# Moving two elementwise steps of a routed mixture of experts between engines: the gate's product to VectorE, the lower expert's weighted bias to ScalarE

**Trace summary.** How to read it: one execution, slowest core, us unless ns; L and a number is a source line. 1 busy time by engine, 2 the same in 40 slices (tenths; PEclk the granted TensorE clock), 3 DMA queues, 4 the chain that set the end, 5 groups by cost and what they waited for, 6 DMA issues and landing times.

```text
span 403.2 us, 11427 instructions
## 1 busy us (share of the span) xinstructions
PE 357.8 (89%) x3213; PEld 338.7 (84%) x3213; DVE 296.0 (73%) x1358; ACT 261.4 (65%) x818; POOL 255.3 (63%) x375
## 2 busy tenths in 40 slices
PE   5898999999999999973979999999999899999950
PEld 5787888888888888863979999999899898999940
DVE  5456888888899999875607778776967686777850
ACT  7647888888888877653136666666576566766730
POOL 6312257776677777657605777767877676777770
PEclk9579999999999999995799999999999999999985
DMA  6244357588997987869577989988898898899000
GB/s 186 78 159 134 128 156 129 170 193 235 191 223 216 222 185 214 202 125 328 209 232 236 273 246 275 283 268 272 270 272 271 245 277 275 254 272 291 3 2 0
DMA packets 64589, 82.66 MB, mean 205 GB/s; under 512 B 7784, under 2 KB 48304, under 8 KB 64528
## 3 DMA queue, kind: packets, MB, share of 16 engines
q1 hardware_dynamic: 57520, 64.09, 58.2%
q0 software_dynamic: 7008, 17.84, 13.2%
HBM read 53.68 MB, written 29.07 MB: 205 GB/s over the span
## 4 chain that ended last, share of the span: by engine, by line
PE 74%; ACT 6%; DMA 6%; issue 5%; DVE 3%; POOL 1%; SPq 1%; POOLq 0%; DVEq 0%; ACTq 0%
PE bank L587 17%; PE bank L596 16%; DMA blk<-region 5%; PE bank L404 5%; PE bank L436 4%; PE bank L421 4%; PE bank L476 4%; PE bank L477 4%; PE bank L500 4%; PE bank L447 3%; ACT xhat L624 3%; PE bank L409 3%; PE bank L580 3%; PE bank L467 3%; PE bank L461 2%
## 5 line engine op out<-in xcount | busy, mean ns | idle before, releaser
L1227 POOL DMA_INDIRECT out<-o_b,blk x91 | 91.8, 1008 | 36.5 <-issue 31.6
L780 ACT ACTIVATE g<-bank,rec 128x128 f32<-128x128 f32 x364 | 103.3, 375 | 1.6 <-PE bank L596 1.6
L587 PE MATMUL bank<-ht,rec 128*128 128x128 f32 x728 | 96.6, 276 | 2.4 <-ACT g L780 1.4
L596 PE MATMUL bank<-w2t,g 128*128 (+1 forms) x728 | 96.1, 275 | 0.2 <-DVE y_b L1090 0.2
L587 PEld LDWEIGHTS bank<-ht,rec 128*128 128x128 f32 x728 | 88.4, 192 | 3.2 <-issue 2.0
L596 PEld LDWEIGHTS bank<-w2t,g 128*128 128x128 f32 x728 | 88.5, 192 | 0.4 <-issue 0.4
L1140 POOL DMA_INDIRECT region<-rows,slots x64 | 69.0, 1078 | 18.5 <-issue 15.9
L773 ACT ACTIVATE ht<-bank 128x128 f32<-128x128 f32 x91 | 25.2, 277 | 72.8 <-PE bank L580 72.8
L1085 DVE SCALAR_TENSOR_TENSOR y_b<-bank,blk,u_b 128x128 f32<-128x128 f32 x91 | 31.8, 350 | 39.7 <-DVE u_b L1074 23.5
L1218 POOL TENSOR_TENSOR f_b<-y_b,blk 128x128 f32<-128x128 f32 x91 | 42.2, 463 | 23.4 <-DVE y_b L1090 20.8
L1074 DVE TENSOR_SCALAR u_b<-b_rows,blk 128x128 f32 (+1 forms) x91 | 44.8, 493 | 11.2 <-issue 6.3
(11 more groups left out here) (169 smaller groups left out, 656.0 us busy)
## 6 DMA issues: line engine op xcount, KB each, us to landing
rec<-records SPq DMA_DIRECT2D x91, 258.0 KB, 4.2
blk<-region SPq DMA_DIRECT2D x91, 194.0 KB, 3.8
records<-w1b SPq DMA_DIRECT2D x56, 129.0 KB
x_in<-in_L_attn_out SPq DMA_DIRECT2D x16, 256.0 KB, 5.5
rows<-gate_rows_dram SPq DMA_DIRECT2D x16, 256.0 KB, 14.2
region<-blank SPq DMA_DIRECT2D x15, 194.0 KB
w_raw<-in_L_ffn_w SPq DMA_DIRECT2D x8, 256.0 KB, 4.4
out<-o_b,blk POOLq DMA_INDIRECT x91
```

The costliest lines, as they stand in the source:

```text
L587: last = mm(bank[1 + i % 2][:, j * P:(j + 1) * P], rec[:, i % CR, column(j):column(j) + P], ht[:, i % 2, :], start=True, stop=True)
L596: last = mm(bank[3 + i % 2][:, (j // 2) * P:(j // 2 + 1) * P], g[:, i % 2, j, :], w, start=(j % 2 == 0), stop=(j % 2 == 1))
L780: activation(g[:, i % 2, j, :], bank[1 + i % 2][:, j * P:(j + 1) * P], ACT.Gelu, bias=rec[:, i % CR, bias(j):bias(j) + 1]).then_inc(g_read ...
L1227: nc.gpsimd.indirect_dma_start(out_rows, bass.IndirectOffsetOnAxis(blk[:, i % BR, TOKEN:TOKEN + 1].bitcast(U32), 0), o_b[:, i % OR, :], No ...
```

**Starting point.**

| what | value |
| --- | --- |
| time, median of 3 runs (lowest to highest) | 402.93 us (402.64 to 404.11) |
| the profiled execution's own time / its span | 405.25 us / 403.2 us |
| busy in the span: TensorE, VectorE, ScalarE, GpSimd | 357.8, 296.0, 261.4, 255.3 us |
| the gate's product on GpSimd (L1218), x91 | 42.2 us, 463 ns each |
| PA x lower bias on VectorE (L1074), x91 | 44.8 us, 493 ns each |
| PB x upper bias (L1078), lower and upper add (L1085, L1090), x91 each | 351, 350, 344 ns each |
| residual's add on VectorE (L1096), x91 | 281 ns each |
| ScalarE's copy of the turned input (L773), x91 | 277 ns each |
| indirect store's issue on GpSimd (L1227), x91 | 91.8 us, 1008 ns each |

**Task.**

```python
def _moe_forward(hidden_states, router_w, w1, b1, w2, b2):
    ...
    logits = jnp.einsum('th,eh->te', x, router_w)
    topk_logits, topk_idx = jax.lax.top_k(logits, K)          # K = 2 of E = 8
    probs = jax.nn.softmax(topk_logits, axis=-1)
    ...                                                       # combine: probs at the two experts, else 0
    hmid = jnp.einsum('th,efh->etf', x, w1) + b1[:, None, :]
    hmid = jax.nn.gelu(hmid, approximate=False)
    y = jnp.einsum('etf,ehf->eth', hmid, w2) + b2[:, None, :]
    out = jnp.einsum('eth,te->th', y, combine)
...
x = x + ga * _L0_attn_ref(h, ...)
h = _layernorm(x, axis=-1) * (1 + cb) + sb
x = x + gb * _L0_ffn_ref(h, ...)
```

**Change tried.** The gate's product is computed by VectorE in place of GpSimd, which is left with the stores. PA x lower bias is computed by ScalarE, two blocks ahead, in a ring of four buffers in place of two; ScalarE therefore reads the lower expert's number from the table for blocks 28 and later, and VectorE reads the upper's alone. VectorE's order in a block becomes: lower add, residual's add of the block before, upper add, upper bias of the block after, gate. The count of bias steps is split into two semaphores.

```diff
--- before.py
+++ after.py
@@ -160,12 +160,12 @@
         table_u = sb("table_u", [32, P], U32)
         tails = sb("tails", [P, NP], U32)
 
-        BR, CR, OR = 16, 12, 4
+        BR, CR, OR, UB = 16, 12, 4, 4
         blk = sb("blk", [P, BR, ROW])
         rec = sb("rec", [P, CR, RECORD])
         ht = sb("ht", [P, 2, P])
         g = sb("g", [P, 2, 4, P])
-        u_b = sb("u_b", [P, 2, P])
+        u_b = sb("u_b", [P, UB, P])
         y_b = sb("y_b", [P, 2, P])
         f_b = sb("f_b", [P, 2, P])
         o_b = sb("o_b", [P, OR, P])
@@ -262,7 +262,8 @@
         mid_made = sem("mid_made")
         g_ready = sem("g_ready")
         y_made = sem("y_made")
-        u_ready = sem("u_ready")
+        b_lower_ready = sem("lower_bias_ready")
+        b_upper_ready = sem("both_biases_ready")
         y_step = sem("y_step")
         f_gated = sem("f_gated")
         o_ready = sem("o_ready")
@@ -780,14 +781,28 @@
                         activation(g[:, i % 2, j, :], bank[1 + i % 2][:, j * P:(j + 1) * P], ACT.Gelu,
                                    bias=rec[:, i % CR, bias(j):bias(j) + 1]).then_inc(g_ready, 1)
 
+                def bias_lower(i, e):
+                    act.wait_ge(blk_loaded[i % BR], 16 * (i // BR + 1))
+                    wait(act, y_step, 2 * (i - UB) + 1)
+                    activation(u_b[:, i % UB, :], b2_rows[:, bass.ds(e, 1), :].rearrange("p a d -> p (a d)"), ACT.Copy,
+                               scale=blk[:, i % BR, PA:PA + 1]).then_inc(b_lower_ready, 1)
+
                 for i in range(3):
                     turned_block(i)
                 hidden(0)
+                act.wait_ge(b2_loaded, 16)
+                bias_lower(0, PAIRS[0][0])
+                bias_lower(1, PAIRS[1][0])
                 for i in range(BLOCKS):
+                    j = i + 2
+                    if j >= NP and j % 4 == 0 and j < BLOCKS:
+                        lower = load(ENGINE.Activation, table_u[2:3, j - NP:min(j + 4, BLOCKS) - NP], E - 1)
                     if i + 3 < BLOCKS:
                         turned_block(i + 3)
                     if i + 1 < BLOCKS:
                         hidden(i + 1)
+                    if j < BLOCKS:
+                        bias_lower(j, PAIRS[j][0] if j < NP else lower[j % 4])
 
             @block.vector
             def _(dve):
@@ -1069,27 +1084,28 @@
                 def of_pair(e):
                     return b2_rows[:, bass.ds(e, 1), :].rearrange("p a d -> p (a d)")
 
-                def bias_lower(i, e):
-                    dve.wait_ge(blk_loaded[i % BR], 16 * (i // BR + 1))
-                    ts(u_b[:, i % 2, :], of_pair(e), blk[:, i % BR, PA:PA + 1], None, ALU.mult).then_inc(u_ready, 1)
-
                 def bias_upper(i, e):
-                    dve.wait_ge(u_ready, 2 * i + 1)
-                    stt(out=u_b[:, i % 2, :], in0=of_pair(e), scalar=blk[:, i % BR, PB:PB + 1], in1=u_b[:, i % 2, :],
-                        op0=ALU.mult, op1=ALU.add).then_inc(u_ready, 1)
+                    dve.wait_ge(b_lower_ready, i + 1)
+                    stt(out=u_b[:, i % UB, :], in0=of_pair(e), scalar=blk[:, i % BR, PB:PB + 1], in1=u_b[:, i % UB, :],
+                        op0=ALU.mult, op1=ALU.add).then_inc(b_upper_ready, 1)
 
                 def add_lower(i):
-                    dve.wait_ge(u_ready, 2 * i + 2)
+                    dve.wait_ge(b_upper_ready, i + 1)
                     dve.wait_ge(y_made, i + 1)
                     wait(dve, f_gated, i - 1)
                     stt(out=y_b[:, i % 2, :], in0=bank[3 + i % 2][:, 0:P], scalar=blk[:, i % BR, PA:PA + 1],
-                        in1=u_b[:, i % 2, :], op0=ALU.mult, op1=ALU.add).then_inc(y_step, 1)
+                        in1=u_b[:, i % UB, :], op0=ALU.mult, op1=ALU.add).then_inc(y_step, 1)
 
                 def add_upper(i):
                     dve.wait_ge(y_step, 2 * i + 1)
                     stt(out=y_b[:, i % 2, :], in0=bank[3 + i % 2][:, P:2 * P], scalar=blk[:, i % BR, PB:PB + 1],
                         in1=y_b[:, i % 2, :], op0=ALU.mult, op1=ALU.add).then_inc(y_step, 1)
 
+                def gate(i):
+                    dve.wait_ge(y_step, 2 * i + 2)
+                    wait(dve, o_ready, i - 1)
+                    tt(f_b[:, i % 2, :], y_b[:, i % 2, :], blk[:, i % BR, GATE:GATE + P], ALU.mult).then_inc(f_gated, 1)
+
                 def finish(i):
                     dve.wait_ge(f_gated, i + 1)
                     wait(dve, stored[i % OR], 16 * (i // OR))
@@ -1097,26 +1113,24 @@
 
                 dve.wait_ge(table_ready, 1)
                 dve.wait_ge(b2_loaded, 16)
-                pairs = []
+                uppers = []
                 for i in range(-1, BLOCKS + 1):
                     if i % 4 == 3 and i + 1 < NP:
-                        pairs = PAIRS[i + 1:i + 5]
+                        uppers = [b for _, b in PAIRS[i + 1:i + 5]]
                     elif i % 4 == 3 and i + 1 < BLOCKS:
                         n = min(4, BLOCKS - i - 1)
-                        lower = load(ENGINE.DVE, table_u[2:3, i + 1 - NP:i + 1 - NP + n], E - 1)
-                        upper = load(ENGINE.DVE, table_u[3:4, i + 1 - NP:i + 1 - NP + n], E - 1)
-                        pairs = list(zip(lower, upper))
+                        uppers = load(ENGINE.DVE, table_u[3:4, i + 1 - NP:i + 1 - NP + n], E - 1)
                     later, now = 0 <= i + 1 < BLOCKS, 0 <= i < BLOCKS
-                    if later:
-                        bias_lower(i + 1, pairs[(i + 1) % 4][0])
                     if now:
                         add_lower(i)
-                    if later:
-                        bias_upper(i + 1, pairs[(i + 1) % 4][1])
+                    if i >= 1:
+                        finish(i - 1)
                     if now:
                         add_upper(i)
-                    if i >= 1:
-                        finish(i - 1)
+                    if later:
+                        bias_upper(i + 1, uppers[(i + 1) % 4])
+                    if now:
+                        gate(i)
 
             @block.gpsimd
             def _(pool):
@@ -1212,12 +1226,6 @@
                     if b is not None:
                         name_tokens(b)
 
-                def gate(i):
-                    pool.wait_ge(y_step, 2 * i + 2)
-                    wait(pool, o_ready, i - 1)
-                    nc.gpsimd.tensor_tensor(f_b[:, i % 2, :], y_b[:, i % 2, :], blk[:, i % BR, GATE:GATE + P],
-                                            ALU.mult).then_inc(f_gated, 1)
-
                 def store(i):
                     pool.wait_ge(o_ready, i + 1)
                     if i == NP:
@@ -1228,11 +1236,8 @@
                         out_rows, bass.IndirectOffsetOnAxis(blk[:, i % BR, TOKEN:TOKEN + 1].bitcast(U32), 0),
                         o_b[:, i % OR, :], None, bounds_check=TOKENS - 1, oob_is_err=False).then_inc(stored[i % OR], 16)
 
-                for i in range(BLOCKS + 1):
-                    if i < BLOCKS:
-                        gate(i)
-                    if i >= 1:
-                        store(i - 1)
+                for i in range(BLOCKS):
+                    store(i)
 
 
 # ---- launch: one core; inputs and outputs as the reference has them ----
```

**Forecast.** TensorE was taken to bound the blocks, its idle time mostly waits for block rows set by loads. Nothing gained mid-stage, 1.6 us at the end: 402.9 - 1.6 gives 401.3 us, range 399.7 to 403.5.

**Effect.** New time over old: 1.0126, so slower.

| | before | with the change |
| --- | --- | --- |
| median (lowest to highest) | 403.23 us (402.64 to 404.11, 4 runs) | 410.31 us (405.12 to 414.44, 4 runs) |
| ratio to before, 95% interval | | 1.0126 (1.0072 to 1.0179) |
| profiled execution's own time / span | 405.25 / 403.2 us | 410.55 / 408.6 us |

The change made the kernel slower in this comparison, where I had forecast a gain. In a later comparison, over ten executions of the change, the ratio was 1.0031 (0.9994 to 1.0068): that interval includes 1, which is no change, so the 1.0126, from three executions, stands on the high side and the size is not sure. (The execution of 414.44 us was disturbed and the ratio leaves it out; in the later comparison two of 409.03 and 409.74 us count as disturbed, so the two of 410 us here may have been so too.)

What follows compares the result with a forecast made beforehand.

Steps and rivals of the forecast that it cites:

- the case to which I gave the largest chance: Whole kernel: time within 0.5% of before, chance 0.48, against 0.36 for faster and 0.16 for slower by over 0.5%.
- the 1.6 us that I had forecast for the end: After TensorE's last work: gate on VectorE, GpSimd's stores follow one another, last store at about 391.5 instead of 393.17.
- the middle of the stage: Steady blocks, TensorE busy 73.94 of 75 us: relief of VectorE and GpSimd there buys nothing.
- neither step that moves: Gate to VectorE, lower bias to ScalarE: claimed not to be in TensorE's way in the middle of the stage.
- The rival that I named: ScalarE's register reads delay a Gelu and SyncE's next loads: about 0.25 us in 16 groups, 405.3 us; slower, chance 0.16.
- The engines' shares: Per block: VectorE gives up 493 ns, takes about 281; GpSimd gives up 463; ScalarE takes about 280.
- this step's price on VectorE: Lower bias in each block: moving it off VectorE was claimed to free 493 ns there.

**Why the prediction was wrong.**

I predicted 401.3 us (399.7 to 403.5), faster; it was 410.31, ratio 1.0126 (1.0072 to 1.0179), and 1.0031 (0.9994 to 1.0068) when measured again. That the second ratio lies within 0.5% of before, the case to which I gave the largest chance, is luck: a loss that I had not forecast nearly cancels a gain that I had. The main cause of the loss: with the gate on VectorE and the residual's add second in its order, each output store is issued about 0.5 us earlier against the loads of the block rows (1.01 us ahead of a group's first load in place of 0.49). Its packets then go ahead of that load's (16 of 16 ahead of the middle of the first block's, by median, in place of 3), the load lands later, and TensorE waits for it: 9.0 us, and 7.0 in a second trace, in place of 3.9. Delaying only the store, with every engine's work and order as in the change, gave 0.9962 (0.9934 to 0.9991) of before, where the undelayed change beside it gave 1.0031. That is 0.4 to 2.7 us less than before, a range that holds the 1.6 us that I had forecast for the end (in its trace the end alone is 0.8 us shorter, 10.2 us in place of 11.0).

- **The step that failed: the middle of the stage was put at nothing.** I read TensorE's idle time as a wait for block rows, called it set by the loads, and then treated it as fixed, because neither step that moves was "in TensorE's way". In place of nothing the change took 6.2 us more from the first transpose to the last (183.1 us in place of 176.9). The way led through the DMA engines, 0.74 to 0.88 busy there: the chain of waits shows that the loads are issued 1.0 us after a Gelu and have about 3.1 us left, and their flight in the trace before was already 2.6 to 4.3 us at the first of a group. A wait with so little room can change with what shares the transport, as it did here with the stores. I asked when engines come free, and not when the store would be sent and what it would meet.
- **The rival that I named was at the right place with the wrong agent.** I put the late loads on ScalarE's register reads. From the Gelu to the load it took 0.99 us before and 1.00 after, and the bias moved alone gave 1.0008 (0.9969 to 1.0047), while the gate moved alone gave 1.0052 (1.0016 to 1.0087).
- **The end went the right way, the sum for it was wrong.** I forecast 1.6 us; from the last transpose to the last store it went from 11.0 to 9.8 us, so 1.2. I put the last store one step of 1.35 us behind the store at 390.12, but in the kernel before one more store, at 391.82, stands between that one and the last. Two steps would end at 392.8 and leave a gain of 0.35 us, so it is partly luck that 1.2 came out: that store, the third-last, itself moved, from 7.9 to 7.1 us behind the last transpose (395.80 in the change), and the last ones followed it at 1.45 and 1.28 us (397.25 and 398.53).
- **The engines' shares were right.** VectorE's gate takes 283 ns (forecast 281), and its busy time fell from 296.0 to 275.4 us. ScalarE's bias is recorded at 427 ns, more than the 280 forecast, but it overlaps its neighbours: the median of ScalarE's idle time before its copy went from 0.59 to 0.30 us, so by my estimate it takes about 0.29 us of the engine.
- **The same wait, taken away, turns the sign.** With a ring of 16 for the weights in place of 12, so that the block loads no longer stand behind the Gelu and are issued 10.7 us ahead, the changed kernel took 398.19 us, 0.9844 (0.9766 to 0.9921) of before, with the stores as early as in the change.

How the store's packets hold the load up is not settled here. The Trainium skill, DMA: Bandwidth & Descriptors, section "Queues, rings and completion order", says that each DMA engine goes round between its queues a packet at a time, and that a load's semaphore increment lands only after every earlier write of that engine, of other queues too. Either would make an earlier store delay a load; the packets' place (0.137 us of a DMA engine in that microsecond in place of 0.068) agrees with both, as does the flight as far as it goes (3.46 us, and 3.34 in a second trace, in place of 3.23); no run here tells them apart, nor from GpSimd's own work on a store, about 1 us, which moves with its packets. Nor is it settled how large the loss is: 0.3% (with an interval that includes none) and 1.3% were measured in two comparisons, both with the gain at the end in them.

**What to carry to other kernels.**

Where the pace-setting engine waits for a transfer that lands at the last moment, look at what else is sent in the microseconds between its issue and its landing, and ask of every change when it will send its own transfers. If the wait can be given room (here four more slots in the ring whose release holds up SyncE's queue), do that first: 0.9844 of the time before with it, 1.0126 and 1.0031 without, for the same work on the engines.

**What the runs showed of the hardware.**

VectorE's lower bias, an operation with one tensor input from SBUF, took a median of 572 ns in the kernel before, where it ran beside GpSimd's gate, and 280 ns with the gate alone moved to VectorE. The two lines, of before and of the gate moved alone, between 215 and 390 us (count, duration in ns least/median/most, first and last start):

```profile
L1074 DVE TENSOR_SCALAR u_b<-b_rows,blk x88: 278/572/732, 215.6 to 387.6; 128x128 f32 x63, 128x128 f32<-128x128 f32 x25
```

```profile
L1075 DVE TENSOR_SCALAR u_b<-b_rows,blk x87: 275/280/485, 214.8 to 387.7; 128x128 f32 x63, 128x128 f32<-128x128 f32 x24
```

Within the kernel before, the 80 of 91 operations that overlapped a gate took a median of 573 ns and the other 11 took 281. The indirect store's issue on GpSimd shows no such effect here: with the gate moved, 85 of the 91 overlapped one, at a median of 280 ns. So some 40% of the 493 ns that I counted as this step's price on VectorE (300 ns, the mean with the gate moved alone) was GpSimd's company. The Trainium skill, SBUF — State Buffer, section "Who interferes with whom", names VectorE's tensor_scalar among the operations that can take the port pair shared with GpSimd, so that whoever comes second waits; the two medians agree with that.
